# Both wide attentions as one program of sixteen rounds, and the front's score matmuls alternating over row groups

**Trace summary.** How to read it: one execution, slowest core, us unless ns; L and a number is a source line. 1 busy time by engine, 2 the same in 40 slices (tenths; PEclk the granted TensorE clock), 3 DMA queues, 4 the chain that set the end, 5 groups by cost and what they waited for, 6 DMA issues and landing times. The chain is left out here.

```text
span 2338.9 us, 47463 instructions
## 1 busy us (share of the span) xinstructions
PE 2194.5 (94%) x18946; PEld 1722.3 (74%) x18946; DVE 1246.3 (53%) x2696; ACT 942.8 (40%) x2582; POOL 323.0 (14%) x624
## 2 busy tenths in 40 slices
PE   7899999999998999999999899999999979898985
PEld 6788888788885777777777577777777766676653
DVE  7867767676642333333333233333333328888786
ACT  3344444545532433333333233333334335454432
POOL 2110110010100000000000000000000024333340
PEclk9899999999999999999999899999999989999997
DMA  7000000020006000000000300000000010000000
GB/s 242 8 25 16 22 20 21 20 100 6 10 10 239 14 0 13 13 13 13 13 0 6 81 11 4 13 13 13 13 5 8 6 32 1 10 15 5 5 5 9
DMA packets 60094, 63.08 MB, mean 27 GB/s; under 512 B 16000, under 2 KB 57024, under 8 KB 58304
## 3 DMA queue, kind: packets, MB, share of 16 engines
q1 hardware_dynamic: 59968, 61.29, 8.0%
HBM read 50.79 MB, written 10.49 MB: 26 GB/s over the span
## 5 line engine op out<-in xcount | busy, mean ns | idle before, releaser
L1421 ACT ACTIVATE l2a_exps<-l2a_ps_s,l2a_shift 128x65 f32<-128x65 f32 x512 | 154.3, 314 | 299.6 <-DVE l2a_shift L1481 299.6
L1410 ACT ACTIVATE l2a_qT<-l2a_ps_q,cols 128x256 f32<-128x256 f32 x256 | 107.5, 471 | 392.6 <-PE l2a_ps_q L1555 392.6
L1616 PE MATMUL l2a_ps_y<-shared,l2a_oT 128*128 128x256 f32 x1024 | 244.8, 382 | 0.7 <-ACT l2a_oT L1427 0.7
L1616 PEld LDWEIGHTS l2a_ps_y<-shared,l2a_oT 128*128 128x128 f32 x1024 | 186.1, 192 | 21.6 <-ACT l2a_oT L1427 1.2
L1469 DVE TENSOR_SCALAR l2a_kT<-l2a_ps_k,cols 128x256 f32<-128x256 f32 x256 | 112.0, 479 | 167.0 <-PE l2a_ps_k L1555 167.0
L1495 DVE COPY l2a_pT<-l2a_ps_p 64x256 f32<-64x256 f32 x256 | 107.9, 422 | 121.4 <-PE l2a_ps_p L1590 119.7
L1477 DVE TENSOR_REDUCE l2a_row_max<-l2a_ps_s 128x4 f32<-128x260 f32 x128 | 54.9, 429 | 191.6 <-PE l2a_ps_s L1578 191.6
L1384 POOL TENSOR_TENSOR l2a_learned<-l2a_exps,l2a_inv_sum 128x4 f32<-128x4 f32 x128 | 26.1, 204 | 871.6 <-DVE l2a_probs L1488 871.6
L1565 PE MATMUL l2a_ps_v<-l_wv,l2a_cT 128*128 128x512 f32 x256 | 128.0, 623 | 0.0
L1565 PE MATMUL l2a_ps_v<-shared,l2a_cT 128*128 128x512 f32 x256 | 127.3, 620 | 0.0
L1555 PEld LDWEIGHTS l2a_ps_k<-l2a_cT,l_wk 128*128 128x128 f32 x512 | 97.7, 191 | 38.2 <-issue 27.8
(11 more groups left out here) (267 smaller groups left out, 4540.8 us busy)
## 6 DMA issues: line engine op xcount, KB each, us to landing
f_c_tile<-in_ctx SPq DMA_DIRECT2D x16, 256.0 KB, 3.3
between<-f_final SPq DMA_DIRECT2D x16, 256.0 KB, 2.2
l2a_c_tile<-in_ctx SPq DMA_DIRECT2D x16, 256.0 KB, 2.8
shared<-in_l_wo SPq DMA_DIRECT2D x2, 2048.0 KB, 18.8
inside<-l2a_y_out SPq DMA_DIRECT2D x16, 256.0 KB, 2.2
f_x_tile<-in_x SPq DMA_DIRECT2D x8, 256.0 KB, 5.2
shared<-in_l_w SPq DMA_DIRECT2D x2, 1024.0 KB, 10.8
l_mlp_w<-in_l_mlp_w SPq DMA_DIRECT2D x2, 1024.0 KB, 11.8
```

Of the source, the lines that this page charges most:

```text
L1410: last = nc.scalar.activation(qT[:, n, :], ps_q[:, n * ROUND:(n + 1) * ROUND], ACT.Identity, bias=col(f"l2_bq{a + 1}", 2 * p + n), scale=1.0)
L1421: nc.scalar.activation(exps[:, m, :], ps_s[:, m * KEYS:(m + 1) * KEYS], ACT.Exp, bias=shift[:, m:m + 1], scale=scale, accum_out=row_sum[:, ...
L1616: nc.tensor.matmul(ps_y[:, u * DIM:(u + 1) * DIM], oT[:, n, u].rearrange("d b q -> d (b q)"), wo[:, 2 * p + n, :], start=(p == 0 and n == ...
```

**Old kernel.**

- median of 3 runs: 2342.7 us (2335.02, 2342.7, 2342.79)
- the profiled execution's own time: 2340.73 us
- its span, first to last instruction: 2338.9 us
- mean granted TensorE clock: 0.969
- busy: PE, PEld, DVE, ACT, POOL: 2194.5, 1722.3, 1246.3, 942.8, 323.0 us
- front, wide attentions, tail: 0 to 704, 704 to 1884, 1884 to 2339 us

**Computes.**

```
L0  decoder layer:  x += self_attention(ln(x));  x += cross_attention(ln(x), ctx);  x += mlp(ln(x))     16 heads of 16
L1  resampler:      x += attention(q = x, kv = [ctx; x]);  x += mlp(rmsnorm(x))                          16 heads of 16
L2  for a in (1, 2):                                                                                     16 heads of 128
        q = ln_a(x) @ wq_a + bq_a;  k = ctx @ wk_a + bk_a;  v = ctx @ wv_a + bv_a
        k = [k; bias_k_a];  v = [v; bias_v_a]                        # one learned key and value
        x += softmax(q k' / sqrt(128)) v @ wo_a + bo_a
    x += mlp(ln(x))
L3  recurrent layer and its feed-forward part
```

**Modification.**

- `wide_attention` becomes `wide_attentions`, called once. Rounds are numbered 0 to 15 through both attentions, and semaphores count on. `over_rounds` runs a loop over rounds 0 to 6, round 7 written out with `more` True, a loop over 8 to 14, and round 15 with `more` False; `of(i)` picks the attention's weights and biases. The last two slots of round 7 thus make the first pairs of round 8. The prologue, the drained last round, the last store's wait, the clearing of semaphores and the wait for the weights between the two go away.
- The second fold moves into slot 1 of round 7: VectorE writes the second gap columns in slot 0, TensorE folds into ps_x, VectorE copies the result in slot 2, and TensorE waits for that copy in slot 5. There are two `gap_out` tiles, and one more memset.
- SP issues `prefetch3` (now `last_loads`) in round 7, after all queries and values of the first attention are projected, ahead of round 7's store. Loads of x in the second attention also wait for the store of that round's rows.
- In the front, the loops of the score steps are turned around: row group g is now the innermost.
- TENSOR_ORDER, VECTOR_ORDER, SCALAR_ORDER and SYNC_ORDER are written anew; the steps are the same, many stand one to several places earlier or later. POOL_ORDER stays.

```diff
 TENSOR_ORDER = """
-xt0:0 kk0:0 ct:0 qq0:0 vv0:0 ct:1 ss0:0 kk1:0 xt0:1 xt0:2 kk0:1 qq0:1 vv0:1 ct:2 kk0:2 ss0:1 qq0:2 kk1:1 tp00:0 tp01:0
+xt0:0 kk0:0 ct:0 qq0:0 vv0:0 ss0:0 kk1:0 ct:1 xt0:1 kk0:1 qq0:1 xt0:2 vv0:1 kk0:2 ss0:1 ct:2 kk1:1 qq0:2 tp00:0 tp01:0
...
@@ scores
-                    for g in range(4):
-                        rows = slice(32 * g, 32 * g + 32)
-                        for c in range(DC):
-                            for m in range(4):
-                                u, b = divmod(m, 2)
+                    for c in range(DC):
+                        for m in range(4):
+                            u, b = divmod(m, 2)
+                            for g in range(4):
+                                rows = slice(32 * g, 32 * g + 32)
                                 last = nc.tensor.matmul(group[g][b * SEQ:(b + 1) * SEQ, u * JOB + c * P:u * JOB + (c + 1) * P],
                                                         qT[s][rows, u, c, b * SEQ:(b + 1) * SEQ], kT[s][rows, c, :, m * SEQ:(m + 1) * SEQ],
                                                         start=True, stop=True)
-                        last.then_inc(filled[4 + g], 1)
+                                if (c, m) == (DC - 1, 3):
+                                    last.then_inc(filled[4 + g], 1)
...
@@ wide_attentions
+        wq, wk, wv, wo = ([w[f"l2_{n}{a + 1}"] for a in range(2)] for n in ("wq", "wk", "wv", "wo"))
+        looped = [0]
+
+        def of(i):
+
+            return i // ROUNDS if isinstance(i, int) else looped[0]
...
+        def over_rounds(engine, body):
+
+            for a in range(2):
+                looped[0] = a
+                with engine.Fori(a * ROUNDS, (a + 1) * ROUNDS - 1) as i:
+                    body(i, True)
+                body((a + 1) * ROUNDS - 1, a == 0)
...
+            def body(i, more):
+                if more:
+                    sp.wait_ge(cT_in_psum, count(i, 1, 0))
+                    sp.nop()
+                    sp.dma_start(c_tile[:], rows_of(ctx, i + 1)).then_inc(c_loaded, 16)
+                    sp.wait_ge(res_b_ready, count(i, 2, 1))
+                    sp.wait_ge(norm.xn_ready, count(i, 2, 1))
+                    if of(i + 1):
+                        sp.wait_ge(stored, (i + 1) * 16 - (ROUNDS - 2) * 16)
+                    sp.nop()
+                    sp.dma_start(x_tile[:], rows_of(x_ins[of(i + 1)], i + 1)).then_inc(x_loaded, 16)
+                if isinstance(i, int) and i == ROUNDS - 1:
+                    sp.wait_ge(q_in_psum, PAIR * ROUNDS)
+                    sp.wait_ge(v_in_psum, 2 * 4 * ROUNDS)
+                    sp.nop()
+                    last_loads(sp)
                 sp.wait_ge(y_ready, count(i, 2, 1))
                 sp.nop()
+                sp.dma_start(rows_of(x_outs[of(i)], i), y_out[:]).then_inc(stored, 16)
...
@@ VectorE, end of a slot
+                if isinstance(i, int) and i == ROUNDS - 1:
+                    if j == 0:
+                        gaps(1)
+                    elif j == 2:
+                        dve.wait_ge(folded_in_psum, 2)
+                        nc.vector.tensor_copy(gap_out[1][0:ONES + 1, :], ps_x[0:ONES + 1, 0:DIM]).then_inc(folded_ready, 1)
...
@@ TensorE, in a slot
                 if j == 5 and more:
                     pe.wait_ge(v_ready, value_event(i, 3, 1))
                     context(i + 1)
+                    if isinstance(i, int) and i == ROUNDS - 1:
+                        pe.wait_ge(folded_ready, 2)
                     norm.transposed(pe, i + 1)
...
                 if j == -1:
+                    pe.wait_ge(*first_wo_in)
+                    fold(0, ps_y)
+                if isinstance(i, int) and i == ROUNDS - 1 and j == 1:
+                    pe.wait_ge(*second_in)
+                    fold(1, ps_x)
```

More of the change, by code:

```diff
@@ L1091, in step @@
                         takes(4 + g, f"Ss{u}:{j:x}")
-                    for g in range(4):
-                        rows = slice(32 * g, 32 * g + 32)
-                        for c in range(DC):
-                            for b in range(PER_TILE):
-                                m = 2 * u + b
+                    for c in range(DC):
+                        for b in range(PER_TILE):
+                            m = 2 * u + b
+                            for g in range(4):
+                                rows = slice(32 * g, 32 * g + 32)
                                 last = nc.tensor.matmul(group[g][b * SEQ:(b + 1) * SEQ, c * JOB:(c + 1) * JOB],
@@ L1216, in scaled, with wide_attentions @@
             last = self.nc.scalar.activation(self.hT[:, c, :], self.ps_x[:, c * 2 * P:(c + 1) * 2 * P], ACT.Identity,
-                                             bias=self.bias_of(c), scale=self.scale_of(c))
+                                             bias=self.bias_of(r, c), scale=self.scale_of(r, c))
         last.then_inc(self.hT_ready, 1)
-def wide_attention(nc, a, x_in, ctx, x_out, w, wo_in, col, row, ident, prefetch=None):
+def wide_attentions(nc, x_ins, ctx, x_outs, w, first_wo_in, second_in, col, row, ident, prefetch, last_loads):
     with ExitStack() as held:
@@ L1326, in slots @@
             slot(0, -1, (0, 1), (0, 0), None, True)
[L1327 to L1329 removed]
+            over_rounds(engine, body)
         def value_block(i, j, more):
@@ L1366, in _ @@
             nc.gpsimd.memset(value_gap[:], 0.0).then_inc(set_up, 1)
-            nc.gpsimd.memset(gap_out[:], 0.0).then_inc(set_up, 1)
+            for a in range(2):
+                nc.gpsimd.memset(gap_out[a][:], 0.0).then_inc(set_up, 1)
             nc.gpsimd.memset(learned[:], 0.0).then_inc(set_up, 1)
-            pool.wait_ge(set_up, 5)
+            pool.wait_ge(set_up, 6)
             nc.gpsimd.memset(learned[:, :, ONES:ONES + 1], 1.0).then_inc(set_up, 1)
-            pool.wait_ge(set_up, 6)
+            pool.wait_ge(set_up, 7)
             norm.inverse_deviations(pool, 0)
@@ L1657, in slot, with fold @@
                 if j == -1:
-                    pe.wait_ge(*wo_in)
-                    pe.wait_ge(gap_ready, 2)
-                    for h in range(HEADS):
-                        last = nc.tensor.matmul(ps_y[0:ONES + 1, 0:DIM], value_gap[:, h, :], wo[:, h, :], start=(h == 0), stop=(h == HEADS - 1))
-                    last.then_inc(folded_in_psum, 1)
+                    pe.wait_ge(*first_wo_in)
[3 more added lines that the diff above has]
+                    fold(1, ps_x)
+            def fold(a, ps):
+                pe.wait_ge(gap_ready, 2 * a + 2)
+                for h in range(HEADS):
+                    last = nc.tensor.matmul(ps[0:ONES + 1, 0:DIM], value_gap[:, h, :], wo[a][:, h, :], start=(h == 0), stop=(h == HEADS - 1))
+                last.then_inc(folded_in_psum, 1)
             context(0)
```

221 lines of the change are left out of this document (104 added, 117 removed).

**Forecast.** TensorE was taken to bound the front after 110 us and the wide attentions, VectorE the start; 2340.7 - 19.5 (seam) - 17.5 (front) = 2303.7 us, given as 2306 on the medians' scale, range 2294 to 2320.

**After the run.** The edit saved 1.4% of the run time.

The changed kernel's median is 2307.4 us (2303.4 to 2308.3) against 2338.9 us (2335.0 to 2342.8) for the kernel before. The ratio is 0.9862, with a 95% interval of 0.9836 to 0.9888. The forecast was 2306 us in a range of 2294 to 2320. The profiled execution's own time is 2303.4 us, span 2301.6. The medians are 31.5 us apart and the two profiled executions 37.3; the forecast added up to 37.0 (the ratio's interval allows 26 to 38) and started from a median of 2342.7 us for the kernel before, which is 2338.9 us with one more run. Part of the close hit on the time is that shift.

A forecast was written before the change was run, and what follows sets the result against it.

The forecast's parts named there:

- The seam: Between the two wide attentions: 26.5 us of extra cost removed, 6.9 us of fold added, -19.5 us.
- The covers named: At the seam: fold waits, last loads, stores, weights and memset are hidden behind other work and put at nothing.
- The decoder's step: Front, L959: a score step falls from 2.59 to 1.16 us with row groups alternating, saving 1.43 us.
- a queue that blocks in order: Decoder's step: a group's last records find their array part full and hold up the next group.
- Rival (a): Issue limits the alternating decoder step at about 2 us: total -26 us, 2317 us, chance 0.12.
- The resampler's loop: Front, L1097: the step already runs on eight parts at 1.16 us, so reordering is worth nothing.
- The eleven steps after 110 us: Front, decoder score steps after 113 us: 11 x 1.43 = 15.7 us, all on TensorE's path.
- rival (b): VectorE or the new orders take back much of the front's gain: front -9 us, 2314 us, chance 0.13.
- one of the prediction's own signs of being wrong: Front, between 110 and 440 us: VectorE waits appearing before L973 or L882 would show the prediction wrong.
- worth its full length: TensorE time taken out after 110 us shortens the kernel by its full length; before that, little.
- The five early steps: Front, decoder score steps before 110 us: 7.2 us, a quarter counted, 1.8 us, since VectorE sets the pace.
- the orders at nothing: Rewritten orders of all engines: no gain or loss taken, 6 us on either side for the range.

The follow-up runs named there:

- the run with six records: Changed kernel, decoder score step sending six matmuls of each row group in a row, then the last two of each: 2315.1 us, one execution.
- the run with four: Changed kernel, decoder score step sending four matmuls of each row group in a row, then the second four of each: 2312.7 us, one execution.
- the seam alone: Changed kernel with the old written orders and old score loops, keeping `wide_attentions`: 2323.0 us, ratio 0.9920 to the kernel before.
- old orders: Changed kernel with all four order strings of the kernel before: 2297.6 us, ratio 0.9812.
- the loops alone: Kernel before with only the decoder's and resampler's score loops turned around, old orders kept: 2318.7 us, ratio 0.9903.
- no second fold: Changed kernel without the second fold's 16 matmuls, the first attention's gap_out copied for the second: 2297.8 us, ratio 0.9806.
- the run with the move taken back: Changed kernel with `ct:1` back ahead of job 0's scores on TensorE and `ce:1` ahead of the score masks on VectorE: 2303.8 us, ratio 0.9848.

**Why the prediction was right, point by point.**

*The seam, -19.5 us.* Right in its sum. Two gaps of 167.2 us became 77.5 + 70.4, so 19.3 us are gone; alone it gave 0.8%. The fold costs 7.2 instead of 6.9 us. (The recorded sum is off by a rounding: 26.5 - 6.9 is 19.6.) The covers named held: no wait of TensorE is in the trace between 1140 and 1370 us, and the store was not late.

*The decoder's step, 1.16 us and 1.43 us saved.* Measured 1.21 and 1.38. The mechanism, a queue that blocks in order when a part of the array holds its four records, was only argued from the windows; the run with six records bears it out to 0.01 us in 1.66. The small miss is the sending pace, which costs little here and 0.3 us in the run with four. Rival (a), in which that pace makes it 2 us, is out: 64 records in 1.21 us are (1.21 - 0.27) / 63 = 15 ns apart. The Trainium skill's 25 ns ("TensorE: Matmul & The Clock Gate", section "Wait — 56ns, not 53.3ns?") doesn't hold for matmuls on different parts of the array, as L1606 had shown.

*The resampler's loop, nothing.* Right: 0.6 us by the steps' own lengths.

*The eleven steps after 110 us, 15.7 us, at full length on TensorE's path.* The lengths of the steps are right, the full length on the path is not shown, and the number that seems to bear it out is luck. From job 0's mark to the front's end the profiles have 570.4 us before and 554.6 after, 15.8 less. But only ten decoder steps lie there (the first of the eleven, at 113 us, comes before the mark), worth 10 x 1.38 + 0.6 = 14.4 us, and the two profiles differ in the clock. The same stretch in all kernels with the same instructions there:

| front | stretch from job 0's mark to the front's end, us | of it at the lower clock, us |
|---|---|---|
| old loops and orders: before; the seam alone | 570.4; 575.9 | 13.7; 23.9 |
| turned loops, old orders: old orders; the loops alone | 555.2; 558.4 | 3.4; 10.2 |
| turned loops, new orders: the change; no second fold | 554.6; 558.8 | 0; 10.2 |

Within each row, 1 us more at the lower clock goes with 0.4 to 0.5 us more in all. By that, an estimate, the kernel before would take 563 to 565 us without such stretches, and the loops and orders win 8 to 10 us here and not 15.8. Of the 4 to 6 us that are missing to 14.4, the traces show 2.5 as waits: TensorE's idle time in the stretch rose from 15.0 us to 17.5. Right behind two of the short steps it waits for VectorE in the changed kernel; the kernel before waited behind none of its steps from 113 us on. Where the rest went stays open.

```profile
276.51 1.32 PE L888 MATMUL f_bank<-f_sources,shared 128*128 128x256 f32 x5 [0.68 <-DVE f_xn L752]
310.75 0.66 PE L882 MATMUL f_bank<-ident,f_xn 128*128 128x128 f32 x4 [0.81 <-DVE f_xn L661]
```

This is rival (b) in small, and one of the prediction's own signs of being wrong: between 110 and 440 us TensorE's waits for VectorE before L882 grew from 0.3 us to 1.3. So "worth its full length" failed for about a third of the sum, and the missing 13.7 us at the lower clock made it up.

*The five early steps, a quarter of 7.2 us, and the orders at nothing.* Here two errors cancelled. I count from the first start of L940, which lies ahead of all scores, to the sixth score step's start: 95.6 us before (17.7 to 113.3), 91.8 and 90.6 with the turned loops and the old orders. So the five early steps won 3.8 to 5.0 us of the 6.9 (5 x 1.38) that they save, and not a quarter; stretches at the lower clock make this uncertain, since the seam alone, with the front of before, has 99.0. VectorE's 88% between 20 and 100 us was not the bound that I took it for. One step did win nothing, the fourth: behind it TensorE waits 1.9 us for a mask of VectorE, and the next matmul starts 3.1 us after the step as before. And the new orders aren't free: the changed kernel has 96.4 us there, so that nothing of the early gain is left, where the forecast had 1.8 us. Of the 4.6 us that they took back by then (96.4 against 91.8), 3.2 us are the wait for bank 0 at 25 us with its lower clock, as the run with the move taken back shows; the rest of their price stays open. The step that failed is the sentence "I take nothing": the moved steps could have been followed bank by bank in the diff. `ct:1` stands right before `xt0:1` there, both fill bank 0, and the copy between them (`ce:1`) had been moved behind four VectorE steps that cost 0.6 us each or more.

**What to carry to other kernels.**

Small matmuls on different row groups overlap only as far as the queue lets them: sent group by group, anything beyond four records for one part of the array stopped all that stood behind (2.59 us a step with eight in a row, 1.93 with six). So alternate the groups (1.21 us); portions of four were second best (1.49). When two programs with a steady inner loop stand one after the other, compare the distance of their loop marks at the seam with the steady one; what exceeds it is the gain of joining them, less the work that must be done anyway. When an order is rewritten together with a faster step, time the old order with the faster step too: here it was the better one, by 4 to 10 us. And before a difference between two traces is called the worth of a change, compare how long each was at the lower clock in that stretch.

**What was not expected of the hardware.**

The same front takes 703.0 us in one profile and 710.9 in another. The same two windows in both traces (the second trace runs 2.4 to 4.0 us later there, so its instructions aren't quite the same); the third number from the end is the granted clock. The kernel before:

```profile
291.00:295.00 4.00, 4.00 (x20) 3.51 (x19) 3.65 (x5) 1.98 (x4) 0.00 (x0) 1.00 0.00 0
387.00:394.00 7.00, 7.00 (x34) 6.15 (x34) 6.86 (x9) 4.62 (x10) 0.00 (x0) 1.00 0.08 17
```

The seam alone:

```profile
291.00:295.00 4.00, 4.00 (x20) 3.20 (x16) 1.96 (x5) 2.30 (x3) 0.69 (x1) 0.57 0.00 0
387.00:394.00 7.00, 7.00 (x47) 5.90 (x42) 6.89 (x15) 2.29 (x4) 0.00 (x0) 0.54 0.01 3
```

TensorE was at 1.2 GHz there, in the midst of busy stretches, in one execution and not in the other. Over all profiles of this study the front spends 17 to 51 us at the lower level, and its end moves with that by up to 8 us. That is a large part of what separates executions of one kernel: of those of the kernel before, the fastest, 2331.5 us, had a mean granted clock of 0.973, and the slowest, 2344.5 us, one of 0.967. What decides whether the clock falls at such a place stays open; both traces have TensorE busy for the whole of these windows, so what went before them would have to be compared.
